# Attention in a macaron kernel: q and k of all heads projected ahead of the loop and stacked by transfers, and one of eight low parts moved to VectorE

### What does this kernel compute?

```python
x = x + 0.5 * ffn0(layernorm(x)); x = x + ssm(layernorm(x)); x = x + 0.5 * ffn0(layernorm(x))
x = x + 0.5 * ffn1(layernorm(x))
x = x + attention(layernorm(x))          # the change is here
x = x + 0.5 * ffn1(layernorm(x))

def attention(x):                        # per batch of 512 tokens
    mixed = (x @ Wqkv.T).reshape(..., 16, 3, 16)     # heads, q/k/v, features
    q, k, v = mixed[..., 0, :], mixed[..., 1, :], mixed[..., 2, :]
    attn = softmax(einsum('gqd,gkd->gqk', q, k) / sqrt(16))
    ctx = einsum('gqk,gkd->gqd', attn, v)
    return ctx @ Wproj.T + bproj
```

### What was edited?

q and k of all heads are projected in the first block: per batch four tiles of 128 rows (eight heads) x 512 tokens, each with a high part by ScalarE and a low part by VectorE, which the DMA queue writes to DRAM. In the loop twelve transfers for each pair read 16 rows each into their places of the stacks; rows that hold zeros and ones are set once. The value tiles get their high and low parts as soon as they are projected and stay for all batches. The low part of unit 2 of each eight is made by VectorE in place of GpSimd. The loop over batches is unrolled, and the second feed-forward of layer 1 has its own xT buffers.

```diff
-        wq = [keep.sb(f"wq_{q}", [P, KD, HEADS, 4, HD], F32R) for q in ("hi", "lo")]
-        wk = [keep.sb(f"wk_{q}", [P, KD, HEADS, 4, HD], F32R) for q in ("hi", "lo")]
-        v_all = keep.sb("v_all", [P, NT, HEADS, HD])
+        vb = keep.sb("v_rows", [P, NT, HEADS, 64], F32R)
+        rows = [[nc.dram_tensor(f"{name}_{w}_{q}", (HEADS * HD, T), F32, kind="Internal").ap() for q in ("hi", "lo")]
+                for w in "qk"]
+        HALVES = 2
+        TILES = 2 * HALVES
+        tiles = [[keep.sb(f"qkT_{q}{j}", [P, L], F32R) for q in ("hi", "lo")] for j in range(2 * TILES)]
...
+            @block.sync
+            def _(sp):
+                for t in range(B * TILES):
+                    b, w, half = t // TILES, t % TILES // HALVES, t % HALVES
+                    sp.wait_ge(s_qlo, t + 1)
+                    for q in range(2):
+                        sp.dma_start(rows[w][q][half * P:(half + 1) * P, b * L:(b + 1) * L], tiles[t % (2 * TILES)][q][:, :].bitcast(F32))\
+                            .then_inc(s_wr[b], 16)
...
+                def project(t):
+
+                    b, w, half = t // TILES, (wq, wk)[t % TILES // HALVES], t % HALVES
+                    for k in range(KD):
+                        last = product(nc, psV[t % 2][:, :],
+                                       [a[:, k, 8 * half:8 * half + 8, :].rearrange("p s d -> p (s d)") for a in w],
+                                       [a[:, k, b * L:(b + 1) * L] for a in xT], k == 0, k == KD - 1)
+                    last.then_inc(s_qk, 1)
+
+                for t in range(TILES):
+                    if t >= 2:
+                        pe.wait_ge(s_qlo, t - 1)
+                    project(t)
                 for t in range(NT):
...
+                for t in range(TILES, B * TILES):
...
+                    project(t)
...
+                def hi(t):
+                    act.wait_ge(s_qk, t + 1)
+                    if t >= 2 * TILES:
+                        act.wait_ge(s_wr[t // TILES - 2], 2 * TILES * 16)
+                    nc.scalar.activation(tiles[t % (2 * TILES)][0][:, :], psV[t % 2][:, :], ACT.Copy).then_inc(s_qhi, 1)
...
+                def lo(t):
+                    dve.wait_ge(s_qhi, t + 1)
+                    nc.vector.tensor_tensor(tiles[t % (2 * TILES)][1][:, :], psV[t % 2][:, :], tiles[t % (2 * TILES)][0][:, :],
+                                            ALU.subtract).then_inc(s_qlo, 1)
...
-                with eng.Fori(0, LAST) as b:
+                for b in range(B):
                     for n in ROUND:
                         step(b, n)
-                for n in ROUND:
-                    step(LAST, n)
...
+            @block.sync
+            def _(sp):
+                for g in range(B * PAIRS):
+                    b, n, j = g // PAIRS, g % PAIRS, g % 4
+                    if n == 0:
+                        sp.wait_ge(s_wr[b], 2 * TILES * 16)
+                    if g >= 4:
+                        sp.wait_ge(s_q2, g - 2)
+                        sp.wait_ge(s_st, (g - 3) * UN)
+                    for stack, landed, sources in ((qs[j], s_qs[j], (rows[0][0], rows[0][0], rows[0][1])),
+                                                   (ks[j], s_ks[j], (rows[1][0], rows[1][1], rows[1][0]))):
+                        for a, source in zip((0, 1, 3), sources):
+                            for h in range(2):
+                                at = 64 * h + HD * a
+                                sp.dma_start(stack[at:at + HD, :].bitcast(F32),
+                                             source[(2 * n + h) * HD:(2 * n + h + 1) * HD, b * L:(b + 1) * L])\
+                                    .then_inc(landed, 16)
...
-                        if there(b, n + 4):
-                            if u in (2, 3):
-                                project(b, n + 4, wq, 3 * u - 6, 3 * u - 4)
-                            if u in (6, 7):
-                                project(b, n + 4, wk, 3 * u - 18, 3 * u - 16)
...
-                        if u == 0 and there(b, n + 3):
-                            k_hi(b, n + 3)
-                        if u == 4 and there(b, n + 4):
-                            q_hi(b, n + 4)
...
-                        if u == 0 and there(b, n + 3):
-                            stack_k(b, n + 3)
+                        if u == BY_DVE + 1 and there(b, n + 1):
+                            probs_lo(b, n + 1)
-                        if u == 6 and there(b, n + 4):
-                            stack_q(b, n + 4)
```

More of the change, by code:

```diff
@@ L1289, in attention @@
     TB = L // P
-    xT, x, ident = M["xT"], M["x"], M["ident"]
+    x, ident = M["x"], M["ident"]
     with Stage(nc, name) as keep:
-        wq = [keep.sb(f"wq_{q}", [P, KD, HEADS, 4, HD], F32R) for q in ("hi", "lo")]
-        wk = [keep.sb(f"wk_{q}", [P, KD, HEADS, 4, HD], F32R) for q in ("hi", "lo")]
         wp = [keep.sb(f"wp_{q}", [P, 4, D], F32R) for q in ("hi", "lo")]
-        v_all = keep.sb("v_all", [P, NT, HEADS, HD])
-        neg_q, neg_k, one_k = (keep.sb(n, [P, 1]) for n in ("neg_q", "neg_k", "one_k"))
-        with Stage(nc, name + "w") as s:
-            wv = [s.sb(f"wv_{q}", [P, KD, HEADS, HD], F32R) for q in ("hi", "lo")]
+        vb = keep.sb("v_rows", [P, NT, HEADS, 64], F32R)
+        rows = [[nc.dram_tensor(f"{name}_{w}_{q}", (HEADS * HD, T), F32, kind="Internal").ap() for q in ("hi", "lo")]
+                for w in "qk"]
+        s_wr = [keep.sem(f"qk_rows{b}") for b in range(B)]
+        HALVES = 2
+        TILES = 2 * HALVES
+        tiles = [[keep.sb(f"qkT_{q}{j}", [P, L], F32R) for q in ("hi", "lo")] for j in range(2 * TILES)]
+        with turned(nc, M), Stage(nc, name + "w") as s:
+            xT = M["xT"]
+            wq, wk, wv = ([s.sb(f"w{w}_{q}", [P, KD, HEADS, HD], F32R) for q in ("hi", "lo")] for w in "qkv")
+            s_qk, s_qhi, s_qlo = (s.sem(n) for n in ("qk", "qk_hi", "qk_lo"))
             wn = s.sb("w_qkv", [P, 6, D])
@@ L1304, in attention @@
             bias = s.sb("bias", [P, D])
-            s_w, s_p, s_b, s_zero, s_pad = (s.sem(n) for n in ("w", "p", "b", "zero", "pad"))
-            s_tw, s_tp, s_hi, s_lo, s_v, s_vout, s_mask, s_bias = (
-                s.sem(n) for n in ("tw", "tp", "hi", "lo", "v", "v_out", "mask", "bias"))
+            s_w, s_p, s_b, s_pad = (s.sem(n) for n in ("w", "p", "b", "pad"))
+            s_tw, s_tp, s_hi, s_lo, s_v, s_vhi, s_vout, s_bias, s_ones = (
+                s.sem(n) for n in ("tw", "tp", "hi", "lo", "v", "v_hi", "v_out", "bias", "ones"))
             def loads(sp):
@@ L1320, in attention @@
             block = s.block()
+            @block.sync
[6 more added lines that the diff above has]
+                            .then_inc(s_wr[b], 16)
             @block.gpsimd
             def _(pool):
[L1324 to L1327, removed]
+                nc.gpsimd.memset(vb[:, :, :, 2 * HD:64].bitcast(F32), 1.0).then_inc(s_ones, 1)
+                pool.wait_ge(s_ones, 1)
                 pool.wait_ge(s_b, 16)
@@ L1350, in _ @@
                         pe.wait_ge(s_vout, t - 1)
+                    else:
+                        pe.wait_ge(s_qlo, TILES - 1 + t)
                     for k in range(KD):
@@ L1355, in _, with pairs, token_rows @@
                     last.then_inc(s_v, 1)
+                for t in range(TILES, B * TILES):
+                    if t < TILES + 2:
+                        pe.wait_ge(s_vout, NT - 1 + t - TILES)
+                    else:
+                        pe.wait_ge(s_qlo, t - 1)
+                    project(t)
             def columns(k, c):
                 return psW[k][:, 0:768].rearrange("p (q m c d) -> p q m c d", q=4, c=3, d=HD)[:, :, :, c, :]
[L1361 to L1366, removed]
+            def pairs(w, k):
+                return w[:, k, :, :].rearrange("p (m q) d -> p q m d", m=4)
+            def token_rows(t):
+                return psV[t % 2][:, 0:D].rearrange("p (h d) -> p h d", d=HD)
             @block.scalar
@@ L1371, in _ @@
                     act.wait_ge(s_tw, k + 1)
[L1372 to L1376, removed]
+                    nc.scalar.activation(pairs(wq[0], k), columns(k, 0), ACT.Copy)
+                    nc.scalar.activation(pairs(wk[0], k), columns(k, 1), ACT.Copy)
+                    nc.scalar.activation(pairs(wv[0], k), columns(k, 2), ACT.Copy).then_inc(s_hi, 1)
+                def hi(t):
[3 more added lines that the diff above has]
+                    nc.scalar.activation(tiles[t % (2 * TILES)][0][:, :], psV[t % 2][:, :], ACT.Copy).then_inc(s_qhi, 1)
                 act.wait_ge(s_tp, 1)
                 nc.scalar.activation(wp[0][:, :, :].rearrange("p m n -> p (m n)"), psP[:, :], ACT.Copy).then_inc(s_hi, 1)
+                for t in range(TILES):
+                    hi(t)
                 for t in range(NT):
                     act.wait_ge(s_v, t + 1)
-                    nc.scalar.activation(v_all[:, t, :, :].rearrange("p h d -> p (h d)"), psV[t % 2][:, 0:D], ACT.Copy)\
-                        .then_inc(s_vout, 1)
```

(77 more changed lines are left out.)

17 lines of the change are left out of this document (removed).

### What did one profiled run look like?

How to read it: one execution, slowest core, us unless ns; L and a number is a source line. 1 busy time by engine, 2 the same in 40 slices (tenths; PEclk the granted TensorE clock), 3 DMA queues, 4 the chain that set the end, 5 groups by cost and what they waited for, 6 DMA issues and landing times. The chain is left out here.

```text
span 3054.0 us, 47284 instructions
## 1 busy us (share of the span) xinstructions
PE 2763.7 (90%) x14144; PEld 1961.3 (64%) x14144; DVE 2027.5 (66%) x3579; ACT 1359.9 (45%) x3256; POOL 1391.6 (46%) x1434
## 2 busy tenths in 40 slices
PE   5997399999999999489948999997999997899998
PEld 2664267767677777256626888885455544688887
DVE  5321689989899999522245666655788885566665
ACT  2221356656556665312222222225989894222222
POOL 1332266767677777333322131304888884122220
PEclk7999599999999999699978999998999997899999
DMA  6111300000000000421132232210000001223221
GB/s 232 42 43 48 65 14 1 14 15 1 15 14 14 1 14 1 155 78 42 41 96 64 79 93 77 77 41 14 1 1 0 1 0 40 68 78 93 77 78 63
DMA packets 143859, 144.50 MB, mean 47 GB/s; under 512 B 64765, under 2 KB 106270, under 8 KB 143590
## 3 DMA queue, kind: packets, MB, share of 16 engines
q1 hardware_dynamic: 131942, 119.17, 12.9%
q0 software_dynamic: 7488, 18.63, 2.0%
q10 hardware_dynamic: 4224, 4.19, 0.4%
HBM read 126.72 MB, written 17.05 MB: 47 GB/s over the span
## 5 line engine op out<-in xcount | busy, mean ns | idle before, releaser
L1497 POOL TENSOR_TENSOR atm_probs_lo<-atm_probs,atm_probs_hi 128x512 fp32r<-128x512 f32 x256 | 329.5, 1311 | 73.9 <-ACT atm_probs_hi L1617 73.5
L556 POOL TENSOR_TENSOR f_e_g_hi<-f_e_raw_g,zero 128x768 fp32r<-128x768 f32 x16 | 24.5, 1531 | 575.9 <-PE f4x_O L76 244.5
L2127 POOL TENSOR_TENSOR ssmm_mix<-ssmm_decay,ssmm_cb 128x512 f32<-128x512 f32 x128 | 189.7, 1482 | 190.5 <-DVE ssmm_decay L2388 177.4
L2365 DVE SCALAR_TENSOR_TENSOR ssmm_conv<-ssmm_padded,ssm_conv_w_x,ssmm_conv 128x512 f32<-128x512 f32 x198 | 211.2, 1067 | 48.6 <-ACT ssmm_conv L2297 46.3
L1664 DVE TENSOR_REDUCE atm_row_max<-atm_S 128x1 f32<-128x512 f32 x256 | 168.4, 678 | 15.4 <-PE atm_S L1538 15.0
L1616 ACT ACTIVATE atm_probs<-atm_T 128x512 f32<-128x512 f32 x256 | 154.1, 602 | 43.1 <-PE atm_T L1557 41.9
L1617 ACT ACTIVATE atm_probs_hi<-atm_T 128x512 fp32r<-128x512 f32 x256 | 155.0, 606 | 0.0
L2388 DVE TENSOR_TENSOR_SCAN ssmm_decay<-ssmm_ps_decay,head_delta 128x512 f32<-128x512 f32 x128 | 154.9, 1210 | 0.0
L2234 PEld LDWEIGHTS ssmm_ps_y<-ssmm_xdt,ssmm_mix 128*128 128x128 f32 x1024 | 127.3, 195 | 32.9 <-issue 32.9
L601 ACT ACTIVATE f6x_h_hi<-f6x_h 128x512 fp32r<-128x512 f32 x96 | 60.6, 632 | 191.6 <-DVE f6x_h L695 191.6
L601 ACT ACTIVATE f4x_h_hi<-f4x_h 128x512 fp32r<-128x512 f32 x96 | 60.6, 632 | 191.5 <-DVE f4x_h L695 191.5
(11 more groups left out here) (664 smaller groups left out, 9013.6 us busy)
## 6 DMA issues: line engine op xcount, KB each, us to landing
f_lanes<-f_weight_rows SPq DMA_DIRECT2D x128, 192.0 KB, 2.8
f_lanes<-f_weight_rows SPq DMA_DIRECT2D x128, 128.0 KB, 2.8
f_w_g<-in_L_ffn_w_dram SPq DMA_DIRECT2D x16, 512.0 KB, 8.6
f_w_u<-in_L_ffn_w_dram SPq DMA_DIRECT2D x16, 512.0 KB, 9.1
f_w_d<-in_L_ffn_w_dram SPq DMA_DIRECT2D x16, 512.0 KB, 10.0
f_lanes<-f_weight_rows SPq DMA_DIRECT2D x128, 64.0 KB, 2.0
f_e_raw_g<-in_L_ffn_wg_dram SPq DMA_DIRECT2D x32, 192.0 KB, 3.2
f_e_raw_u<-in_L_ffn_wu_dram SPq DMA_DIRECT2D x32, 192.0 KB, 3.7
```

Of the source, the lines that this page charges most:

```text
L1497: nc.gpsimd.tensor_tensor(pr[j][1][:, :], pT[j][:, :], pr[j][0][:, :], ALU.subtract)\
L2127: nc.gpsimd.tensor_tensor(mt[j][:, :, :], lt[j][:, :, :], cb[j][:, :].unsqueeze(1).to_broadcast([P, HG, P]), ALU.mult)\
L2365: nc.vector.scalar_tensor_tensor(acc[j][0:m, :], xr[j][0:m, t:t + L], w[:, col, t], acc[j][0:m, :], ALU.mult, ALU.add).then_inc(s_cv if k ...
```

### How long did it take before?

| | |
|---|---|
| median of three runs | 3049.7 us |
| the profiled execution | 3055.75 us, span 3054.0 us |
| TensorE busy | 2763.7 us (90%) |
| VectorE busy | 2027.5 us (66%) |
| ScalarE busy | 1359.9 us (45%) |
| GpSimd busy | 1391.6 us (46%) |
| mean granted clock of TensorE | 0.939 |

### Faster or slower?

Run time stayed within half a per cent, up by 0.33%.

The changed kernel takes 3062.3 us (median of 16 runs, 3058.0 to 3069.6) against 3050.8 us before, now also a median of 16: ratio 1.0033, 95% interval 1.0024 to 1.0041, so it is slower by 0.33%. Its profiled execution has a span of 3062.1 us.

What follows compares the result with a forecast made beforehand. The prediction took the loop as bound by ScalarE and by handovers between engines in order; -45 + 24 + 1 - 3 = -23 us gave 3027 us, range 3000 to 3054.

Steps and rivals of the forecast that it cites:

- 45 us less in the loop: Attention loop: a head pair falls from 12.6 to about 11.2 us, over 32 pairs 45 us saved.
- 24 more for sixteen new projection tiles: Ahead of the loop: each 512-column tile with its two evacuations takes 1.5 us, 24 us more in all.
- 1 more for the value tiles: Ahead of the loop: the sixteen value tiles take 1 us more for their second evacuation.
- 3 less for weight copies: Ahead of the loop: fewer copies of the weights save 3 us.
- the price of VectorE's low part: Loop: one low part per pair costs VectorE 0.74 to 1.68 us, leaving it filled with 9.8 to 10.8 us.
- the share of waiting: Loop: if it stays as it is, a pair takes about 11.2 us.
- ScalarE and handovers: Loop: bound by ScalarE, filled with 11.2 us per pair, and by handovers between engines in order.
- overlap of records: Loop, steady stretch: TensorE's 97% busy is made of overlapping pipelined records.
- 12.6 us a pair: Loop before the change: 402.8 us from first to last score product start, divided evenly over 32 head pairs.
- a short start: Transfers of q and k: they lie off the path except for a short start, with no time entered.
- the way to a slower kernel that was forecast: Loop: lower clock or late transfers keep 12.6 us a pair, new tiles paid in full, 3073 us; slower: chance 0.14.

### Why was the prediction wrong?

The prediction said 3027 us, 23 us faster, from four terms: 45 us less in the loop, 24 more for sixteen new projection tiles, 1 more for the value tiles, 3 less for weight copies. The measured change is 11.5 us slower (ratio 1.0033, interval 1.0024 to 1.0041); cut at the same events, the trace of the attention grew from 494.0 to 506.4 us.

**Main cause.** The saving is there, but three costs in the way the change was laid out take it up: VectorE's weight copies that wait out GpSimd's long memset and bias addition, 24 small memsets ahead of the first score product, and the low part moved to VectorE. With the three removed together the kernel took 3018.3 us, ratio 0.9889 (0.9873 to 0.9906), and the attention 458.8 us in place of 506.4. One by one, by the traces: 14.4 us up to the first score product for the copies, 7.5 for the memsets, and 23.4 in the loop for the low part, together 45.3 of the 47.6. Most of the rest is a tail that was 2.8 us shorter, for which no cause was found.

**The loop, forecast 45 us less: too much, and by two errors that partly cancel.** The stretch from the first to the last score product fell from 402.8 to 369.4 us, by 33.4. The step that failed is the price of VectorE's low part. Its duration was right, 1.09 us between the forecast bounds of 0.74 and 1.68, but the forecast entered it as VectorE time only, on an engine that it took to have room, and let the share of waiting stay as it was. Between the score products and the value products it is a link that others wait for: a value product waited 0.89 us for a low part that took 1.58 behind GpSimd's. In the loop TensorE waited 12.2 us for these low parts and 8.2 for row maxima, 14 times of 19 for one that came some 4 us behind a low part of 1.3 to 1.6 us; with this operation alone back on GpSimd these waits were 1.8 and 1.8 us, and the loop took 346.0 us. So the rest of the change had saved 56.8 us, 11.8 more than forecast, and the moved operation took 23.4 of it back. Of these 23.4 some 7 us are falls of the granted clock: near 2205, 2255 and 2475 us the spacings of the pairs (by VectorE's second operation on the maxima) are 13.4 + 11.8, 13.9 + 12.1 and 14.1 + 12.1 us against 12.2 + 11.4, which makes 1.6 + 2.4 + 2.6 = 6.6 us. The rest is mainly the pairs themselves, two of which take 23.6 us with the operation on VectorE and 22.4 without; 0.9 of the 1.2 us lies in the pair whose low part takes 1.58 us (12.2 against 11.3). The falls vary from kernel to kernel: with the copies and memsets repaired the clock fell only once in the loop, and taking the low part off VectorE was then worth 18.2 us (364.6 against 346.4).

**What bounds the loop, forecast ScalarE and handovers: only partly right.** With twelve unused products of 512 columns for each pair put back into TensorE's stream, and nothing else, the loop took 388.4 us, against 369.4 changed and 402.8 before. In the undisturbed stretches two pairs took 26.3 us before, 25.2 with the products back and 23.6 in the changed kernel, so at least a part of the gain is TensorE's. Its 97% busy before was read as overlap of records and set aside; in part it was a true limit. The waits point the same way: TensorE waited 14.6 us in the whole loop before the change and 53.5 in the changed one, while ScalarE, forecast as the limit, waited 41.9 us for TensorE's second score product before the change:

```profile
L1616 ACT ACTIVATE atm_probs<-atm_T 128x512 f32<-128x512 f32 x256 | 154.1, 602 | 43.1 <-PE atm_T L1557 41.9
```

How large TensorE's part is stays open. The products were put back with the waits that the old ones had, and with them VectorE's low part took 0.68 us in all pairs but the first, where in the changed kernel it took 1.58 in every second one. Nor was it tried why the gain is so uneven: before the change the pairs alternated between 14.5 and 11.8 us, and with all low parts on GpSimd they take 11.3 and 11.1, so 3.2 of the 3.9 us of two pairs come from the longer one. The forecast divided the loop evenly, 12.6 us a pair.

**The new tiles, forecast 24 + 1 us: nearly right.** The stretch of the projections grew from 14.8 to 42.4 us, 27.6 more, and with twelve of the sixteen tiles left out 19.8 us went away, 1.65 a tile against a forecast of 1.5.

**The weight copies, forecast 3 us less: wrong sign.** From the first weight transpose to the first product it took 18.2 us instead of 8.5. Fewer copies of the weights to stacks were counted; that the memset of the ones, now 8192 columns in one instruction and followed at once by the bias addition of 8.9 us, would lie beside VectorE's four copies was not looked at. These copies took 16.2 us instead of 1.6. With only the memset held back until the copies were done they took 0.9, and the kernel 3042.1 us, ratio 0.9955 (0.9938 to 0.9972). From the first transpose to the first product it was then 5.0 us, 3.5 less than before the change, so the 3 us forecast for fewer copies were there once the two engines no longer met.

The Trainium skill's page SBUF — State Buffer, section Who interferes with whom, says that VectorE in a mode that uses both of its port pairs, which copies can enter, contends with GpSimd for a shared pair, and that whoever issues first holds it for the whole instruction. The trace agrees: one copy shows 7.03 us beside a memset of 6.92, another 8.89 beside an addition of 8.92, though either is under 0.3 us of work, and the copies beside memsets of 0.3 to 0.4 us took 0.4 to 0.5.

**The start of the loop, forecast as a short start and entered at nothing: 6.9 us longer.** The gap from the last evacuation to the first score product grew from 9.3 to 16.2 us, and it is not the transfers that set it but the 24 memsets of 0.48 us on VectorE, some 0.6 apart. With these set earlier by GpSimd the gap fell by 7.5 us, and then the first pair's transfers ended it. In the loop itself the trace of waits shows no score product that waited for a transfer, so of the way to a slower kernel that was forecast (a thinner stream with a lower clock, or late transfers) the late transfers didn't happen, and the clock cost some 7 us in the loop. That way ended at 3073 us with no gain in the loop at all; the measured kernel kept 33.4 us of gain there and was slow for other reasons.

By the account of the trace the forecasts missed by 11.6 us in the loop, 12.7 at the weight copies, 6.9 at the start, 2.6 in the tiles and 1.6 in the tail: 35.4 us, the distance from -23 to +12.4.

### What carries over to other kernels?

Before a long GpSimd instruction is added or merged from short ones, look at which VectorE operations within SBUF lie beside it in time, and who waits for those; here a copy of 0.3 us took as long as the GpSimd instruction, 7.0 and 8.9 us. An operation that is moved to an engine with free time is priced by who waits for it there, in that engine's order, and not by its duration alone. Set constants of buffers in a block where an engine idles, not at the head of the stage whose first product needs them.

### What did the runs show of the hardware?

The same subtraction of 128x512 within SBUF took 0.68 us on VectorE when GpSimd was idle and up to 1.59 when it started behind one of GpSimd's. Where it started 0.08 us ahead of GpSimd's, it kept its 0.68 us, though the two overlapped for 0.6. A row maximum from PSUM kept its 0.68 us beside GpSimd either way.

The granted clock of TensorE fell inside a busy loop. It was 1.00 all through the loop before the change (97% busy), with the products put back (98%) and with all low parts on GpSimd (86%); in the changed kernel (84%) it fell three times to half, the lower level of 1.2 GHz, for 7 to 10 us each, though the longest wait of TensorE from 2185 to 2205 us was 0.7 us. The first fall came right behind a wait for VectorE's low part and one for a row maximum. The Trainium skill's page TensorE: Matmul & The Clock Gate, section Part 1: The HAM clock gate, calls the throttled state the default from which activity releases the engine; the trace agrees at the start of the loop, where the clock stood at 0.50 from 2140 to 2170 us behind 17.5 us of idling. With the same low part on VectorE, but the memset held back, the constant rows set earlier too, or twelve tiles left out, it fell once in the loop. Why it falls in these loops and not with all low parts on GpSimd was not tried.

After the loop the same tail took 37.5 us in three of the kernels, 42.5 to 42.6 in three others, and 40.9 before the change and 39.7 with all three repairs, with the clock at 0.50 in different stretches of it; single traces of variants that differ by less than 5 us should therefore be compared stretch by stretch.
